# A setup stage that loads 32-partition slices from two DMA queues and reorders its first layer, ahead of an LSTM loop

### Which function is being tuned?

```python
c   = layernorm(cond) * ln_gamma + ln_beta             # 8 x 512
w   = gelu(c @ W1 + bias1) @ W2 + bias2                # W2 is 512 x 16384 (32 MB)
a1, b1, a2, b2 = split(w, 4)                           # each 8 x 512 x 8
mid = gelu(x @ base_down + (x . a2) . b2)
x   = x + (x + mid @ base_up.T + a1 . (b1 . mid))      # the mixer
xz  = x @ Wx + b                                       # input part of the gates
for t in range(1024):                                  # LSTM, h0 = cond
    z = xz[:, t] + h @ Wh
    i, f, o = sigmoid(z[0:3]); g = tanh(z[3])
    cell = f * cell + i * g;  h = o * tanh(cell)
out = x + h of every step
```

### What does the change do?

It has five parts. (1) The four transfers of Wh, and the four of Wx, are dealt out over two queues: slices 0 and 2 stay where they were, slices 1 and 3 are issued by ScalarE. (2) base_down is issued by ScalarE behind the four Gelus instead of by SyncE between W2's tiles. (3) bias2 comes as 16 rows of 1024 values, is transposed by 8 TensorE instructions and copied by VectorE, instead of being loaded by 8-value pieces straight into place. (4) The first layer's four groups of matmuls write to four banks, so that none waits for the Gelu before it, and stand ahead of base_up's transposes, which now wait for the Gelus; a Gelu on one column is run early. (5) The loop of TensorE is given `head_slot`, a fixed instruction slot within a fetch block for its first instruction.

```diff
@@ -114,9 +114,11 @@
         NW = 3
         w2_sb = [take(P, KC, P * R) for _ in range(NW)]
         bup, w1_sb = (w2_sb[2][:, 2 * i:2 * i + 2, :].rearrange("p a (b n) -> p (a b) n", b=2) for i in range(2))
-        bias_u = take(P, WT, R)
+        bias_u = take(P, R, WT)
+        warm = take(NB, 1)
         ft = take(P, R, 32)
         a2_n = take(P, KC, BR)
+        bias_w = arena[0:WT, at[0]:at[0] + P * R]
         a1_n = take(P, KC, 2, BR)
         b2_n = take(P, KC, 2, BR)
         a2_t = take(BR, D)
@@ -147,8 +149,11 @@
         ld_w1 = sem("ld_w1")
         ld_wh = sem("ld_wh")
         ld_wx = sem("ld_wx")
+        ld_wx_odd = sem("ld_wx_odd")
         ld_bup = sem("ld_bup")
         ld_bias2 = sem("ld_bias2")
+        bu_ps = sem("bu_ps")
+        bu_ok = sem("bu_ok")
         ld_w2 = [sem(f"ld_w2_{i}") for i in range(NW)]
         ad_ps = sem("ad_ps")
         ad_zero = sem("ad_zero")
@@ -204,15 +209,14 @@
                 sp.dma_start(w1_sb, W1.rearrange("(c p) n -> p c n", p=P)).then_inc(ld_w1, 16)
                 sp.dma_start(bup, base_up.rearrange("(c p) n -> p c n", p=P)).then_inc(ld_bup, 16)
                 for q, rows in enumerate(lanes(Wh)):
-                    sp.dma_start(wh32[32 * q:32 * q + 32], rows).then_inc(ld_wh, 16)
+                    if q % 2 == 0:
+                        sp.dma_start(wh32[32 * q:32 * q + 32], rows).then_inc(ld_wh, 16)
                 for i in range(2):
                     sp.dma_start(w2_sb[i], w2_v[i]).then_inc(ld_w2[i], 16)
 
                 sp.wait_ge(hid_ps, KC)
                 sp.wait_ge(bup_ps, KC)
                 sp.dma_start(w2_sb[2], w2_v[2]).then_inc(ld_w2[2], 16)
-                for q, rows in enumerate(lanes(base_down)):
-                    sp.dma_start(based[32 * q:32 * q + 32], rows).then_inc(ld_based, 16)
                 with sp.Fori(1, WT // NW) as r:
                     for i in range(NW):
                         sp.wait_ge(ad_ps, r * NW + (i + 1 - NW))
@@ -250,8 +254,9 @@
                 pool.wait_ge(wlo_ok, 2 * KC)
                 pool.wait_ge(h0_ps, 1)
                 for q, rows in enumerate(lanes(Wx)):
-                    pool.dma_start(wx32[32 * q:32 * q + 32], rows).then_inc(ld_wx, 16)
-                pool.wait_ge(ld_wx, 16 * KC)
+                    if q % 2 == 0:
+                        pool.dma_start(wx32[32 * q:32 * q + 32], rows).then_inc(ld_wx, 16)
+                pool.wait_ge(ld_wx, 16 * KC // 2)
 
             @block.vector
             def _(dve):
@@ -306,7 +311,7 @@
                     dve.wait_ge(ad_tr, w + 1)
                     for dst in ((a1_n[:, q, 0], a1_n[:, q, 1]), (b1_c[:, q],), (a2_n[:, q],), (b2_n[:, q, 0], b2_n[:, q, 1]))[j]:
                         nc.vector.tensor_tensor(dst.rearrange("p (b r) -> p r b", r=R), ft[:, :, 0:NB],
-                                                bias_u[:, w, :].unsqueeze(2).to_broadcast([P, R, NB]),
+                                                bias_u[:, :, w].unsqueeze(2).to_broadcast([P, R, NB]),
                                                 ALU.add).then_inc(fac_ok, 1)
 
 
@@ -330,7 +335,9 @@
                 nc.vector.tensor_scalar(gate_scale[:], wexp, 1.0 / (W_TOP * H_SCALE), None, ALU.mult).then_inc(ws_step, 1)
                 dve.wait_ge(ws_step, 7)
 
-                dve.wait_ge(ld_bias2, 16)
+                dve.wait_ge(bu_ps, 1)
+                nc.vector.tensor_copy(bias_u, banks[1][:, 128:256].rearrange("p (r w) -> p r w", r=R)).then_inc(bu_ok, 1)
+                dve.wait_ge(bu_ok, 1)
                 for kb in range(KC):
                     for lo, hi, sc in ((0, 3 * D, w_scale_h), (3 * D, 4 * D, w_scale)):
                         nc.vector.tensor_scalar(wh_hi[:, kb, lo:hi], wh32[:, kb, lo:hi], sc[:, 0:1], None,
@@ -357,7 +364,8 @@
                 for w in range(KC, 2 * KC):
                     take_tile(w)
 
-                dve.wait_ge(ld_wx, 16 * KC)
+                dve.wait_ge(ld_wx, 16 * KC // 2)
+                dve.wait_ge(ld_wx_odd, 16 * KC // 2)
                 for kb in range(KC):
                     take_tile(2 * KC + kb)
                     for g in range(G):
@@ -389,14 +397,25 @@
                     for gp in range(2):
                         act.dma_start(brow[8 * h + 4 * gp:8 * h + 4 * gp + 4, :].rearrange("q (v r) -> q v r", v=2),
                                       bv[h, gp]).then_inc(ld_bias, 16)
-                act.dma_start(bias_u, bias2.rearrange("(w p r) -> p w r", p=P, r=R)).then_inc(ld_bias2, 16)
+                act.dma_start(bias_w, bias2.rearrange("(w n) -> w n", w=WT)).then_inc(ld_bias2, 16)
+                for q, rows in enumerate(lanes(Wh)):
+                    if q % 2 == 1:
+                        act.dma_start(wh32[32 * q:32 * q + 32], rows).then_inc(ld_wh, 16)
                 act.wait_ge(ln_step, 3)
                 nc.scalar.activation(sdev, veps, ACT.Sqrt).then_inc(sdev_ok, 1)
+                nc.scalar.activation(warm, veps, ACT.Gelu)
                 act.wait_ge(ld_bias, 16 * 5)
                 for i in range(KC):
                     act.wait_ge(hid_ps, i + 1)
-                    nc.scalar.activation(hidT[:, i, :], banks[0][:, 64 + i * NB:64 + (i + 1) * NB], ACT.Gelu,
+                    nc.scalar.activation(hidT[:, i, :], banks[4 + i][:, 0:NB], ACT.Gelu,
                                          bias=b1_sb[:, i:i + 1]).then_inc(hid_ok, 1)
+                for q, rows in enumerate(lanes(base_down)):
+                    act.dma_start(based[32 * q:32 * q + 32], rows).then_inc(ld_based, 16)
+                act.wait_ge(wlo_ok, 2 * KC)
+                act.wait_ge(h0_ps, 1)
+                for q, rows in enumerate(lanes(Wx)):
+                    if q % 2 == 1:
+                        act.dma_start(wx32[32 * q:32 * q + 32], rows).then_inc(ld_wx_odd, 16)
             @block.tensor
             def _(pe):
                 pe.wait_ge(ident_ok, 1)
@@ -408,27 +427,32 @@
                 pe.wait_ge(ld_bias, 16 * 5)
                 nc.tensor.transpose(banks[1][:, 64:64 + NCB], brow, ident[0:NCB, 0:NCB]).then_inc(condT_ps, 1)
 
+                pe.wait_ge(cn_ok, 1)
+                for c in range(KC):
+                    mm = nc.tensor.transpose(banks[0][:, c * NB:(c + 1) * NB], cn[:, c * P:(c + 1) * P], ident[0:NB, 0:NB])
+                mm.then_inc(cT_ps, 1)
+
+                pe.wait_ge(cT_ok, 1)
+                pe.wait_ge(ld_w1, 16)
+                for i in range(KC):
+                    for c in range(KC):
+                        mm = nc.tensor.matmul(banks[4 + i][:, 0:NB], w1_sb[:, c, i * P:(i + 1) * P], cT[:, c, :],
+                                              start=(c == 0), stop=(c == KC - 1))
+                    mm.then_inc(hid_ps, 1)
+
+                pe.wait_ge(ld_bias2, 16)
+                pe.wait_ge(condT_ok, 1)
+                for r in range(R):
+                    mm = nc.tensor.transpose(banks[1][:, P + WT * r:P + WT * (r + 1)],
+                                             bias_w.rearrange("w (p r) -> w r p", r=R)[:, r], ident[0:WT, 0:WT])
+                mm.then_inc(bu_ps, 1)
                 pe.wait_ge(ld_bup, 16)
                 for lc in range(KC):
+                    pe.wait_ge(hid_ok, lc + 1)
                     for kc in range(KC):
                         mm = nc.tensor.transpose(banks[4 + lc][:, kc * P:(kc + 1) * P], bup[:, kc, lc * P:(lc + 1) * P],
                                                  ident[:])
                     mm.then_inc(bup_ps, 1)
-
-                pe.wait_ge(cn_ok, 1)
-                for c in range(KC):
-                    mm = nc.tensor.transpose(banks[0][:, c * NB:(c + 1) * NB], cn[:, c * P:(c + 1) * P], ident[0:NB, 0:NB])
-                mm.then_inc(cT_ps, 1)
-
-                pe.wait_ge(cT_ok, 1)
-                pe.wait_ge(ld_w1, 16)
-                for i in range(KC):
-                    if i:
-                        pe.wait_ge(hid_ok, i)
-                    for c in range(KC):
-                        mm = nc.tensor.matmul(banks[0][:, 64 + i * NB:64 + (i + 1) * NB], w1_sb[:, c, i * P:(i + 1) * P], cT[:, c, :],
-                                              start=(c == 0), stop=(c == KC - 1))
-                    mm.then_inc(hid_ps, 1)
 
                 pe.wait_ge(condT_ok, 1)
                 pe.wait_ge(ld_wh, 16 * KC)
@@ -749,7 +773,8 @@
                 pe.wait_ge(state_ok, 5)
                 pe.wait_ge(h0_in, 1)
 
-                with nc.Fori(0, NBLK // 2, engines=[mybir.EngineType.PE], hint_back_edge=True) as r:
+                with nc.Fori(0, NBLK // 2, engines=[mybir.EngineType.PE], hint_back_edge=True,
+                             head_slot={mybir.EngineType.PE: 204}) as r:
                     for blk in range(2):
                         n = 2 * r + blk
                         for s in range(TB):
```

More of the change, by code:

```diff
@@ L409, in _ @@
                 nc.tensor.transpose(banks[1][:, 64:64 + NCB], brow, ident[0:NCB, 0:NCB]).then_inc(condT_ps, 1)
[L411 to L416, removed]
                 pe.wait_ge(cn_ok, 1)
```

(13 more changed lines are left out.)

### What did one profiled run look like?

The page is one execution under the profiler, slowest core; times in us unless marked ns, Lnnn a source line. Parts: engine busy times, 40 slices in busy tenths (PEclk is TensorE's granted clock), DMA queues, the critical chain, the costliest instruction groups (busy, mean ns, idle before and its releaser), DMA issues.

```text
span 4149.3 us, 186212 instructions
## 1 busy us (share of the span) xinstructions
PE 3996.3 (96%) x75725; PEld 3202.8 (77%) x75725; DVE 2731.7 (66%) x14932; ACT 1543.0 (37%) x6815; POOL 474.4 (11%) x1305
## 2 busy tenths in 40 slices
PE   4899999999999999999999999999999999999998
PEld 1477777877777887777787777778777778877776
DVE  3256666666666666666666666666666666666666
ACT  0033333333333433333333333333333333333333
POOL 0101111111111111111111111111111111111111
PEclk7999999999999999999999999999999999999999
DMA  9400000000000000000000000000000000000000
GB/s 289 164 10 8 11 13 14 11 13 13 5 14 13 13 11 13 14 5 14 13 11 13 13 10 9 14 13 10 13 13 6 12 13 13 11 14 13 6 13 18
DMA packets 90918, 93.09 MB, mean 22 GB/s; under 512 B 9625, under 2 KB 79257, under 8 KB 89025
## 3 DMA queue, kind: packets, MB, share of 16 engines
q1 hardware_dynamic: 86800, 76.62, 6.4%
q0 software_dynamic: 608, 4.26, 0.4%
q10 hardware_dynamic: 2640, 0.08, 0.0%
HBM read 63.56 MB, written 17.30 MB: 19 GB/s over the span
## 4 chain that ended last, share of the span: by engine, by line
PE 90%; DVE 5%; issue 1%; ACT 1%; POOL 0%; DVEq 0%; POOLq 0%
PE bank L729 45%; PE bank L716 25%; PE bank L677 6%; PE bank L699 6%; PE bank L741 5%; DVE zt L874 2%; PE bank L682 1%; PE bank L704 1%; DVE z L879 1%; PE bank L665 1%; PE bank L689 1%; DVE parts L886 1%; ACT gt L800 1%; DVE h_st L915 0%; DVE h_st L902 0%
## 5 line engine op out<-in xcount | busy, mean ns | idle before, releaser
L729 PE MATMUL bank<-wh_hi,h_st 128*32 128x256 f16 x32768 | 1867.1, 274 | 51.5 <-DVE h_st L915 51.3
L729 PE MATMUL bank<-wh_lo,h_st 128*32 128x256 f16 x32768 | 1858.1, 273 | 2.0 <-issue 1.7
L874 DVE STREAM_TRANSPOSE zt<-bank 128x256 f32<-128x256 f32 x2048 | 912.5, 446 | 745.1 <-PE bank L729 738.5
L800 ACT ACTIVATE gt<-z 128x64 f32<-128x64 f32 x2048 | 524.9, 256 | 2066.3 <-DVE z L879 1919.6
L716 PE MATMUL bank<-arena,wx_l 128*128 (+1 forms) x4224 | 1191.2, 404 | 5.1 <-issue 3.1
L729 PEld LDWEIGHTS bank<-wh_hi,h_st 128*32 128x32 f16 x32768 | 874.9, 96 | 342.3 <-DVE h_st L915 316.3
L716 PEld LDWEIGHTS bank<-arena,wx_l 128*128 128x128 f32 x4224 | 717.2, 189 | 281.9 <-issue 222.6
L729 PEld LDWEIGHTS bank<-wh_lo,h_st 128*32 128x32 f16 x32768 | 880.4, 97 | 20.8 <-issue 5.7
L641 POOL COPY arena<-hc 128x32 f32 x1024 | 247.0, 241 | 3460.5 <-DVE hc L907 3460.5
L886 DVE SCALAR_TENSOR_TENSOR parts<-gt 128x32 f32<-128x32 f32 x2048 | 393.7, 192 | 242.1 <-ACT gt L800 242.1
L811 ACT ACTIVATE tc<-gt 128x16 f32<-128x16 f32 x2048 | 424.1, 207 | 276.2 <-DVE gt L893 276.2
(11 more groups left out here) (108 smaller groups left out, 1441.4 us busy)
## 6 DMA issues: line engine op xcount, KB each, us to landing
arena<-in_L_cond_W_dram SPq DMA_DIRECT2D x16, 2048.0 KB, 17.1
arena<-in_x_dram SPq DMA_DIRECT2D x140, 128.0 KB, 3.1
out_dram<-arena SPq DMA_DIRECT2D x264, 64.0 KB, 1.8
arena<-in_L_cond_Wh_dram SPq DMA_DIRECT2D x4, 1024.0 KB, 20.9
arena<-in_L_cond_Wx_dram POOLq DMA_DIRECT2D x4, 1024.0 KB, 21.9
arena<-in_L_cond_W_dram SPq DMA_DIRECT2D x1, 1024.0 KB, 5.8
arena<-in_L_cond_base_up_dram SPq DMA_DIRECT2D x1, 1024.0 KB, 9.9
based<-in_L_cond_base_down_dram SPq DMA_DIRECT2D x4, 256.0 KB, 17.7
```

Source lines behind the costliest of these rows:

```text
L729: mm = nc.tensor.matmul(z_bank[n_half][32 * q:32 * q + 4 * NB, 0:256], h_st[:, parity, kb, :], wh_v[part][:, kb, :, q, 64 * n_half:64 * n_ ...
L800: nc.scalar.activation(gt[half][:, 0:8, :], z[half][:], ACT.Tanh, scale=gate_s).then_inc(gt_ok[half], 1)
L874: nc.vector.transpose(zt[half][:].rearrange("p a b -> p (a b)"), z_bank[half][:, 0:256]).then_inc(zt_ok[half], 1)
```

### How fast was the old version?

| what | before |
|---|---|
| time, median of 3 runs | 4154.85 us (4151.16 to 4160.14) |
| time of the profiled execution | 4151.06 us |
| its span | 4149.3 us |
| granted TensorE clock, mean | 0.991 |
| PE busy | 3996.3 us (96%) |
| VectorE busy | 2731.7 us (66%) |
| ScalarE busy | 1543.0 us (37%) |
| chain that ended last: PE, DVE, issue, ACT | 90%, 5%, 1%, 1% |
| first VectorE work behind the setup (start of the clearing of `h_st`) | 153.69 us |

### What was predicted before the run?

The prediction took DMA transfers to bound the setup, where the change acts. Of a 20 us ceiling (Wh 10, Wx 8, base_down 2) it counted 17: 4154.85 - 17 = 4138 us, between 4124 and 4150.

### Did it help?

The edit hardly moved the run time (-0.20%).

The changed kernel takes 4147.32 us (median of 15 runs; 4144.11 to 4150.16), the kernel before in the same sessions 4155.4 (15 runs): 8.1 us less, a ratio of 0.9980 with an interval of 0.9972 to 0.9988. The profiled execution took 4144.5 us, its span is 4142.6. The sign is the one forecast; the size is a little under half of the 17 us.

What follows compares the result with a forecast made beforehand.

Steps and rivals of the forecast that it cites:

- The sign: Whole kernel: forecast to become faster, chance 0.80; within 0.2% had 0.12, slower 0.08.
- the 17 us: Whole kernel: the saving forecast, all in the setup's transfers, counted as 17 out of a ceiling of 20 us.
- Transfers set the pace of the setup: Setup: TensorE's tiles of W2 wait 48.5 us for data, so time saved on transfers lies on the path.
- a ceiling of 20: Setup: the most the transfers could save, 20 us: at most 10 for Wh, 8 for Wx, 2 for base_down.
- A load on 32 partitions runs at about half rate: Setup transfers: 207 GB/s while slices of Wh go to 32 partitions, 409 while W2 goes to all 128.
- Two such loads on two queues come nearer to the full rate: Setup: two 32-partition loads on different partitions side by side should come nearer to the full rate of 409 GB/s.
- 10 for Wh and 8 for Wx: Setup: Wh from 20.3 to 10.2 us, at most 10 saved; Wx, at a mean of 245 GB/s, shrinks by 8.
- the start beside W1 and base_up: Setup: Wh's odd slices start beside these loads, so pairing is imperfect; 17 us counted instead of 20.
- base_down gives 2 us: Setup: base_down's load, 1 MB, may give 2 us by the same ratio of rates.
- bias2 and the first layer are worth nothing: Setup: the first layer's banks, early Gelu and bias2's transposes work while TensorE waits for Wh; given nothing.
- The loop stays as it is: Loop: its 80 waits for h, 51.3 us, were left as they are, with no gain or loss.
- The strongest counter-case: Loop: fixed slot or shifted code lengthens waits for h by half, adding 26 us, to 4164; slower had 0.08.

### Why was the prediction wrong, and what made the 8 us?

**The main cause.** The kernel became 8.1 us faster, 4155.4 to 4147.32, and the dealing of Wh and Wx over two queues has no part in it: with the dealing undone and all else as changed it took 4145.07 us. Two things made the time. In the setup, 4.8 us (first work behind it at 148.90 us instead of 153.69): base_down is loaded from 23 to 39 us through ScalarE's queue, in turns with Wh and then with W2's first tile, and no longer by itself, behind W2's third tile. Put back there, with the rest of the change kept but the dealing, the setup ended at 153.29 us instead of 148.70. In the loop, about 3 us: VectorE has one copy more ahead of its loop, and the kernel before with a single needless copy added there took 4150.58 us against 4153.56, ratio 0.9987 (0.9978 to 0.9996), with a setup of 153.33 us. That the loop's part of the change is this same shift is argued, from its size and from the waits below: no run takes the copy out of the changed kernel. The two other kernels with the copy and a setup as long as before, bias2's rows alone and base_down put back late, had medians 3.5 and 3.3 us under the kernel before, but intervals of the ratio that reach past 1 (0.9984 to 1.0003 and 0.9988 to 1.0007).

**Transfers set the pace of the setup: right.** Loaded on 128 partitions instead of 32, the same rows on the same queues shortened the setup from 148.90 to 126.89 us and the kernel to 4125.33. The weights then lie in another order, so that kernel's output is another one; its work is the same.

**A load on 32 partitions runs at about half rate: right.** 207 GB/s before; 413 and 400 in the windows from 10 to 30 us when the same transfers fill 128 partitions. The price was about right too: 22 us, where the prediction had a ceiling of 20. The Trainium skill, SBUF — State Buffer, section on Door 1, the DMA port swizzle, gives partitions 0 to 31 eight of 16 ports and an asymptote near 218 GB/s; the trace's 207 agrees with it.

**Two such loads on two queues come nearer to the full rate: wrong, and this is the step that failed.** It carried 18 of the 20 us of the ceiling, 10 for Wh and 8 for Wx. For Wh the loads hardly met: base_up stands ahead of Wh in SyncE's queue, and beside ScalarE's slices, packet by packet, its rows of 2 KB lasted until 21 us instead of 11. ScalarE's slices were through at 20.8 us and SyncE's had begun at 18.9, and Wh was complete at 32.84 us instead of 32.59. The prediction saw the start beside W1 and base_up and took off 3 us in all; it cost the whole 10. For Wx the slices did run side by side, beside a tile of W2, and the rate did not rise: from 70 to 80 us it was 226 GB/s with slices 0 and 2 on one queue and 1 and 3 on the other, 254 with 0 and 1 on one and 2 and 3 on the other, and 236 and 238 with all four on one queue, before the change and with its dealing undone. What Wx gained in that window, 1.78 MB instead of 1.57, W2's tile lost, 0.48 instead of 0.79. The forecast took a mean rate of a mix, 245 GB/s with Wx beside a tile of W2, to mean that the other half of the engines' capacity was free. But their busy share was 1.0 in those windows: whatever holds an engine up while it writes to 32 partitions holds up all that it carries. That last reading is argued from the rates, and no run has two slices of Wh side by side with nothing else. The Trainium skill, DMA: Bandwidth & Descriptors, section Rules for kernel authors, advises against two transfers to disjoint partition halves, since both go through the same 16 engines; the 254 GB/s of Wx from two halves, against 236 and 238 on one queue, agree with it, but for some 7 per cent.

**base_down gives 2 us: right in kind, too small, and for another reason than the one given.** It did not gain from a partner on other partitions; it moved to another place. Behind W2's third tile its four slices held the transfers at 176 to 274 GB/s for 7 us, in which about 400 were to be had. In its new place about half of its bytes ran beside Wh, where the rate was low anyway, and half in turns with W2's first tile: with the dealing undone, the windows up to 40 us move 210, 214, 241 and 307 GB/s, in sum 972, before 212, 213, 207 and 349, in sum 981, so about as many bytes by then, with base_down's among them. Behind that the two windows move 409 and 409 instead of 346 and 327: 145 x 10 us = 1.45 MB more, or 3.5 us at 410. That is most of the 4.8 to 5.0 us; the rest is not traced to a row. The queue alone is not it: issued by ScalarE, but moving among W2's later tiles from 42 to 56 us, base_down left the setup at 152.44 to 152.51 us.

**bias2 and the first layer are worth nothing: wrong as a sum.** Alone, bias2's rows shortened the setup by 0.2 us and base_down's move by 1.2; the first layer ahead with base_down's move by 1.25. Together they make 4.8 to 5.0, for ScalarE's queue must be free of bias2's 2048 pieces, which took 43.5 us to land and kept base_down behind them though it had been issued from 16.1 us on. The first layer lets ScalarE issue base_down at 17 us instead of 27, but no run has bias2's rows and base_down's move without it, so what it adds is not shown. The prediction added up the parts as if each had a worth of its own.

**The loop stays as it is: wrong, and the wrong way round from the risk named.** The strongest counter-case was that shifted code lengthens the waits for h. They went from 51.3 to 43.7 us; the loop's waits on nothing in the profile rose from 1.7 to 5.7, so that 3.6 us are left, the size of the loop's part. In the four kernels whose VectorE code ahead of the loop was that of before the waits for h were 49.5 to 51.3 us, in the seven with the one copy more 43.2 to 45.6, in one trace of each. The slot fixed for TensorE's loop did not do it: alone it left the time at 4155.84 against 4154.88. Why a shift of VectorE's code by so little shortens these waits is open; no run here looks into instruction fetching.

So that the kernel became faster at all is in part luck: the step that carried the forecast gave nothing, and the gain came from terms put at 2 us and at nothing.

### What carries over to other kernels?

A load that filled 32 partitions held the engines at a low rate in every queueing tried here; what helped was a layout that fills all partitions, or a place in the order where the transfers are slow anyway. Before two loads are said to run side by side, look at the queues' packets: what stands ahead in a queue decides when a load begins. When a change has several parts, ask which of them has to come first for another to act, and price the group, not the parts. And with differences of 0.1% in a kernel that is one long loop, time a kernel in which only the code ahead of the loop is shifted before a gain is put down to the work that was moved.

### What was not expected of the hardware?

The destination alone, 32 or 128 partitions, made 207 or about 410 GB/s of the same rows, with the DMA engines fully busy in either case. A transfer cut into 2048 pieces of 32 bytes, only 64 KB, took 41 to 44 us to land beside the big ones and stopped all that stood behind it in its queue. Two queues took turns about packet by packet, 193 packets each from 10 to 18 us, so the one with rows of 2 KB moved 0.40 MB while the one with rows of 8 KB moved 1.45, and base_up finished at 21 us instead of 11. And one tiny copy ahead of a loop of 4 ms came with a median 3.0 us lower (ratio 0.9978 to 0.9996).
